# Probabilities times values in two pieces per block of queries

**Profiler page.** The page is one execution under the profiler, slowest core; times in us unless marked ns, Lnnn a source line. Parts: engine busy times, 40 slices in busy tenths (PEclk is TensorE's granted clock), DMA queues, the critical chain, the costliest instruction groups (busy, mean ns, idle before and its releaser), DMA issues. The chain is left out here.

```text
span 1201.2 us, 23965 instructions
## 1 busy us (share of the span) xinstructions
PE 986.6 (82%) x7961; PEld 788.0 (66%) x7962; DVE 802.0 (67%) x1968; ACT 631.3 (53%) x1465; POOL 263.8 (22%) x288
## 2 busy tenths in 40 slices
PE   4967999987456389999991399898999776999998
PEld 4946788775345388888771266767676554777785
DVE  5066666668757674444444888797878774898997
ACT  0003444334344205544444577686867575888886
POOL 1048200013300167777773140000000000000000
PEclk9978999997757659999996599999999977999999
DMA  7033100000000201111125010000000004556530
GB/s 272 5 95 113 67 0 0 1 1 1 0 1 1 71 2 50 51 50 52 50 51 151 11 63 1 1 0 0 0 0 0 1 1 113 111 91 116 100 87 18
DMA packets 32711, 54.02 MB, mean 45 GB/s; under 512 B 4194, under 2 KB 17906, under 8 KB 32008
## 3 DMA queue, kind: packets, MB, share of 16 engines
q1 hardware_dynamic: 28040, 43.75, 13.9%
q0 software_dynamic: 4608, 9.45, 2.8%
HBM read 44.14 MB, written 9.04 MB: 44 GB/s over the span
## 5 line engine op out<-in xcount | busy, mean ns | idle before, releaser
L1932 DVE TENSOR_REDUCE f_neg_max<-psum 128x1 f32<-128x128 f32 (+7 forms) x128 | 95.7, 753 | 17.0 <-PE psum L1860 15.5
L1634 ACT ACTIVATE e_hid<-psum,f_b 128x512 f32<-128x512 f32 x128 | 87.6, 690 | 30.9 <-PE psum L88 28.9
L923 PE MATMUL psum<-ident,y 128*128 128x128 f32 x128 | 33.2, 410 | 85.0 <-ACT y L883 84.3
L1988 ACT ACTIVATE f_prob<-psum,f_neg_max 128x128 f32<-128x128 f32 (+7 forms) x128 | 95.1, 743 | 13.3 <-DVE f_neg_max L1932 11.6
L1874 PE MATMUL psum<-ident,f_prob 128*128 128x128 f32 x576 | 90.8, 286 | 11.9 <-ACT f_prob L1988 9.9
L1702 DVE TENSOR_TENSOR e_weighted<-e_hid,e_gate_all 128x512 f32<-128x512 f32 x128 | 87.6, 685 | 11.3 <-DMA e_gate_all<-gate_rows 11.3
L1434 DVE TENSOR_TENSOR e_hid<-e_gate,psum 128x342 f32<-128x342 f32 x72 | 36.8, 511 | 80.1 <-ACT e_gate L1388 78.5
L923 PEld LDWEIGHTS psum<-ident,y 128*128 128x128 f32 x128 | 21.8, 206 | 96.5 <-ACT y L883 95.8
L1393 ACT COPY e_hidT<-psum 128x128 f32<-128x128 f32 (+1 forms) x216 | 42.7, 271 | 67.5 <-PE psum L1336 67.4
L1295 POOL DMA_INDIRECT y_rows<-e_y_out,e_scatter_to x72 | 71.0, 987 | 28.6 <-issue 19.8
L1291 POOL DMA_INDIRECT e_x_in<-x_rows,e_gather_from x72 | 69.8, 969 | 26.7 <-issue 21.6
(11 more groups left out here) (377 smaller groups left out, 2731.3 us busy)
## 6 DMA issues: line engine op xcount, KB each, us to landing
e_gate_all<-gate_rows SPq DMA_DIRECT2D x16, 1024.0 KB, 11.5
conv_taps<-in_taps SPq DMA_DIRECT2D x8, 448.0 KB, 9.5
b_stage<-in_w SPq DMA_DIRECT2D x4, 684.0 KB, 4.7
conv_x<-in_x_conv SPq DMA_DIRECT2D x2, 1024.0 KB, 6.2
resid<-in_x_tok SPq DMA_DIRECT2D x1, 2048.0 KB, 14.1
x_rows<-y SPq DMA_DIRECT2D x1, 2048.0 KB, 8.7
e_xT_hi<-y_rows SPq DMA_DIRECT2D x4, 512.0 KB, 7.0
e_xT_lo<-y_rows SPq DMA_DIRECT2D x4, 512.0 KB, 7.4
```

Source lines behind the costliest of these rows:

```text
L923: mm = t.transpose(ps[:, m, b * P:b * P + P], xh[:, m * B + b], k.ident[:])
L1634: s.activation(hid[n % HID][:], ps[:, n % 4], ACT.Gelu, bias=k.f1_b[:, n:n + 1]).then_inc(hid_taken, 1)
L1932: v.tensor_reduce(neg_max[:, n:n + 1], sc(n), AX.X, ALU.max, negate=True).then_inc(max_ready, 1)
L1988: s.activation(prob[n % 4][:, 0:(n // HEADS + 1) * P], sc(n), ACT.Exp, bias=neg_max[:, n:n + 1], accum_out=total[:, n:n + 1]).then_inc(pro ...
```

**Old kernel.**

| | before |
|---|---|
| median of 3 runs | 1203.59 us (1202.88 to 1204.62) |
| the profiled execution | 1202.93 us |
| its span in the trace | 1201.2 us |
| TensorE matmuls busy | 986.6 us (82%) |
| VectorE busy | 802.0 us (67%) |
| ScalarE busy | 631.3 us (53%) |
| 10 us of late steps (866 to 876): TensorE, VectorE, ScalarE busy | 9.95, 8.84, 7.63 us, granted clock 1.00 |

**Reference program.**

```python
qkv = x @ W_attn
q, k, v = jnp.split(qkv, 3, axis=2)
q, k, v = (to_heads(q), to_heads(k), to_heads(v))
att = jnp.einsum('bhqd,bhkd->bhqk', q, k) * scale
att = jnp.where(causal, att, jnp.finfo(att.dtype).min)
att = jax.nn.softmax(att, axis=-1)
y = jnp.einsum('bhqk,bhkd->bhqd', att, v)
y = y.transpose(0, 2, 1, 3).reshape(B, T, C)
return y @ W_proj
```

**Patch.** Pieces 0 and 2 of each block of queries become empty, and pieces 1 and 3 take their products as well: piece 1 the first half of the blocks of keys, piece 3 the rest. The same products are made, in the same order among themselves. Blocks of queries 0 and 1 come out as before.

```diff
-        piece = lambda qi, i: range(i * (qi + 1) // 4, (i + 1) * (qi + 1) // 4)
+        piece = lambda qi, i: range((i - 1) * (qi + 1) // 4, (i + 1) * (qi + 1) // 4) if i % 2 else ()
```

**Forecast.** The prediction took a two-step loop between TensorE and VectorE without slack as the bound: 1.3 us per batch for six moved blocks, the rest roughly cancelling, +5 us over four batches, to 1208.5 us, range 1202 to 1212 us.

**Effect.** Slower: a run takes 0.61% more time than it did.

The kernel takes 1210.66 us in the median of four runs (1210.35 to 1211.77), against 1203.32 us of four runs before (1202.88 to 1204.62). The ratio is 1.0061, with a 95% interval of 1.0043 to 1.0078, so the change costs 7.3 us. The profiled execution after has a span of 1210.0 us.

The account below looks back on a forecast made before the run.

Parts of the forecast that it names:

- The loop: Over two steps without slack: scores, maximum, copy, next step's transposes, its piece, scores again; it carries the pieces of odd steps.
- The sign: TensorE's transposes start 0.05 to 0.06 us after VectorE's copy ends, at every second step from the 19th on.
- The price of a block of keys moved: Pieces in odd steps: 16 matmuls take 0.58 us, 8 take 0.35 us, so each block moved adds about 0.22 us.
- Six blocks on the loop, 1.3 us a batch: One block of keys moved in each of six odd steps, 19 to 29, costing 1.3 us per batch.
- Removed pieces are worth nothing: Pieces of even steps lie off the loop; without them TensorE reaches its next transposes sooner and waits for the copy.
- gains and losses outside the loop roughly cancel: Before the six odd steps and behind the last scores: about 0.1 us either way.
- The whole, 5 us: Whole kernel over four batches: +5 us, to 1208.5 us; slower was given a chance of 0.68.
- The strongest rival: Unseen slack, TensorE sets the pace: 36 removed pieces give back up to 0.35 us each, 12.6 us, 1191 us; faster 0.14.

**Why the prediction was right, and where it fell short.**

**The cause.** The kernel became 7.3 us slower, and 5.1 us of that is lost because the two pieces that remain lie in odd steps, on a loop that has no slack. This loss is that of the stretch of full steps, from the causal mask's matmul in step 16 to that in step 30, in four batches. Enlarging the odd pieces alone, with the even ones kept, cost 1.51 us in a batch there, and as much without the even pieces; the whole then took 1210.86 us (1204.76 us for the kernel before beside it). Leaving out the even pieces alone saved 0.24 us of 24.94 us there. The rest of the 7.3 us is not traced to the change.

**The loop (right).** The prediction said that TensorE, though busy nearly all of the time, does not set the pace; that a loop over two steps does: scores, the row maximum on VectorE, its copy of the transposes before, TensorE's next transposes, which overwrite what was copied, that step's piece, scores again. The sign was a distance of 0.05 to 0.06 us between the end of the copy and the start of the transposes at every second step, from the 19th on. After the change the distance is still 0.05 us, and the time that TensorE idles ahead of those transposes, waiting for the copy, has grown from 1.2 to 14.7 us in the attention stage.

**The price of a block of keys moved (right).** It was to be 0.22 us, from two pieces of different length before; in the loop read from the timeline it was 0.21 us (4.07 instead of 3.86 us for two steps).

**Six blocks on the loop, 1.3 us a batch (right).** The stretch of full steps took 26.22 instead of 24.93 us, 5.1 us in four batches.

**Removed pieces are worth nothing (right from step 18 to step 30).** With them left out and nothing put in their place, 22.03 us were measured from step 18 to step 30, and 22.04 us before. Between steps 16 and 18 they were worth 0.24 us, since there the transposes did not yet wait for the copy; a block of keys added in step 17 took 0.21 us of that back. Behind step 30 they were worth 0.39 us in a batch, and enlarging the odd pieces alone cost 0.35 us there; after the change it took 0.04 us more than before. So the forecast that gains and losses outside the loop roughly cancel held in these two places.

**The whole, 5 us (mis-sized).** The term that fell short is what lies outside the loop: the prediction put it at about 0.1 us either way in a batch, and in the profiled executions it came to 1.7 us over the whole attention stage (271.19 us instead of 264.33 us), on top of the loop's 5.1 us. Nearly all of that, 1.11 + 0.47 us, was lost at the starts: in the steps ahead of step 16 and in the projections ahead of the first batch, up to step 15 with the same instructions as before. What differs there is TensorE's clock. In every batch of both kernels TensorE waits 2.27 us for ScalarE ahead of the batch's first transposes. From some step behind that wait on, the mask's matmul takes 0.33 us instead of 0.23 us, for three to five steps before and for four to seven after. The stretch from the first mask to step 16 of the first batch shows it (its length, then busy us and count of matmuls, weight loads, VectorE, ScalarE and GpSimd, then the granted clock). Before:

```profile
703.13:718.52 15.39, 12.64 (x101) 8.52 (x99) 12.97 (x34) 11.78 (x41) 3.30 (x1) 0.89 0.00 1
```

and after:

```profile
704.36:720.28 15.92, 13.54 (x102) 9.35 (x100) 13.04 (x34) 11.77 (x41) 3.30 (x1) 0.79 0.00 1
```

In all four batches before, the granted clock of this stretch was 0.89, with 14.95 to 15.39 us. The two batches after the change at 0.89 took 15.02 and 14.92 us, and the two at 0.79 took 15.92 and 16.03 us. In the projections ahead of the first batch the granted clock was 0.94 before and 0.91 after. That the change lengthens these low stretches is not shown: with the odd pieces enlarged alone, the starts up to step 16 were 0.5 us shorter in sum than before, not longer. The remaining difference between the traces, 1.9 us, lies outside the stage, where the program is the same.

**The strongest rival (refuted).** It was that TensorE sets the pace and each of 36 pieces removed gives back 0.35 us, 12.6 us in all. Leaving out those pieces, their products included, gave 3.6 us in the median, and no gain at all from step 18 to step 30.

**What the prediction did not see.** It took the odd steps for the tight ones and the even ones for free. They are free only as long as the odd steps' loop is the slower. With both pieces put into even steps the kernel took 1210.46 us, and there the even steps' transposes waited for the copy. Two loops interleave, each as long as two steps, and the four pieces before spread their work over both: ten blocks of keys in the odd steps 17 to 29, seven in the even steps 16 to 28. The change put all of it on one of them. With one half on each, the stretch went back to 25.08 us (halves as pieces 1 and 2) and 25.35 us (pieces 0 and 3), though the whole kernels, at 1212.18 and 1208.71 us, stayed slower than the kernel before.

**What to carry to other kernels.**

An engine that is busy 99% of the time need not be the bottleneck: look for an instruction that starts a constant few hundredths of a microsecond after another engine's at every turn, and follow that loop. When work on it is regrouped, ask on which turn of the loop each part lands, since work in the other turn is free only up to the point where its own loop binds. Here fewer and larger bursts cost time when they all fell on the same turn, and the saved switches showed up as waits elsewhere.

**What the runs showed of the hardware that was not expected.**

The steady steps repeat to 0.03 us over batches, and effects of two edits add up to 0.01 us (0.24 and 1.51 us), so a trace of one execution settled what whole times, which spread by some microseconds, could not.

A piece of these products delays what follows by more than its length. Five transposes took 0.65 us from their start to the piece behind them in the kernel before,

```profile
853.18 0.71 PE L1874 MATMUL psum<-ident,f_prob 128*128 128x128 f32 x5
853.83 0.43 PE L1887 MATMUL psum<-f_probT,f_val 128*32 128x128 f32 x8
```

and 0.48 us to the scores where no piece was between, after the change:

```profile
861.89 0.72 PE L1874 MATMUL psum<-ident,f_prob 128*128 128x128 f32 x5
862.37 0.59 PE L1858 MATMUL psum<-f_k,f_q 128*128 128x512 f32 x2
```

Ahead of pieces the weight loads show an idle 0.17 us that the profile puts down to nothing it can see. The Trainium skill (TensorEngine Tiling (Array Packing), Key Properties) states that a change of the tiling mode drains TensorE. The pieces use 32 columns of weights and the transposes 128, and the 0.17 us would fit such a drain, though no run here took the switch away by itself. The change made fewer of these switches (such idle times ahead of pieces fell from 89 to 45 in the stage), and what it saved by them was lost in the wait for the copy.
